# New order of jobs on all engines; the product of input gate and cell gate of the p=4 recurrence on POOL instead of VectorE

## What was changed

The lists of all five engines are replaced by other ones; they hold the same jobs as before, and on POOL 24 new ones, IG. An IG job is the product sigmoid(i) * tanh(gg) of one half of a p=4 step behind the first (3 steps, 2 halves, 4 iterations). VectorE makes it no longer; it multiplies the cell with the forget gate and then waits for POOL's product before it adds. The PSUM banks of TensorE's jobs are new too. The diff, with the lists cut to the first and last lines of some and POOL's whole:

```diff
--- before.py
+++ after.py
 PE_ORDER = """
-    U0@0 U1@1 W@23 Z0@4 Z1@5 U2@6 Y0@7 Y1@0 U3@1 Z2@2 Z3@3 1: U0@4 0: P@5 Y3@6 H1@1 Y2@3 H0@0 H3@2 H2@7 E@51
-    L102@643 L100@027 L101@643 L103@027 1: U1@1 Z0@5 0: L200@643 L201@027 1: Z1@5 Y0@4 0: LN@1 1: U2@6 0: L210@3205
-    L211@1742 1: Y1@6 Z2@0 U3@3 Y2@5 0: L301@714 L300@206 1: Z3@3 2: U0@1 0: L311@5470 L310@2631 1: Y3@5 0:
...
-    L430@5273 N1@1 L431@4602 N2@5 3: H0@7 H2@3 2: N3@1 3: H3@6 2: N0@4 3: H1@0 L100@527 L102@134 L101@605 L103@271
-    L200@340 L201@526 2: GX3@1 GX2@7 GX0@3 GX1@4 3: L210@5026 L211@1453 L301@072 2: Q0@6 Q1@4 V1@1 V0@5 3: L300@370
-    L311@2416 2: SC@7 3: L310@0354 L321@2160 2: AB1@7 AB0@3 3: L320@5162 L400@043 L401@715 2: MW0@6 MW1@2 3:
-    L410@4017 2: O0@3 O2@5 O1@2 3: L411@4601 L420@7324 2: O3@6 3: L421@0175 N0@2 L430@6431 N1@0 L431@7526 N2@4 N3@3
-    GM0@1057 GM1 GM2 GX2 GX1 GX0 GX3 Q0@2 Q1@6 V1@4 V0@3 SC@5 AB1@0 AB0@1 MW1@7 MW0@2 O1@4 O0@6 O2@3 O3@5
+    U0@0 W@12 U1@3 Z0@4 U2@5 Y0@6 Z1@7 U3@0 Z2@1 Y1@2 H0@3 Y2@4 1: U0@7 0: Z3@6 H1@5 Y3@1 H2@0 1: Z0@2 0: P@3 1:
+    U2@4 Y0@6 0: H3@5 E@71 L101@023 L102@465 L100@023 1: U1@4 0: L103@651 L200@702 1: Z2@3 0: L201@651 2: U0@4 0:
+    LN@0 1: Y2@7 0: L210@2356 L211@1032 1: Z1@7 0: L301@564 2: Z0@1 1: U3@0 Y1@3 0: L300@256 L311@4715 1: Z3@0 0:
...
+    L431@2735 L430@0162 N0@7 3: H2@4 H3@3 2: N3@5 3: H1@0 H0@1 L100@627 L102@453 L101@016 L103@274 L200@530 L201@126
+    2: GX2@7 GX0@5 GX1@3 GX3@0 3: L210@1723 L211@4601 2: Q0@7 Q1@2 3: L301@354 2: V1@6 SC@0 V0@1 3: L300@732
+    L311@5461 2: AB0@3 AB1@0 3: L310@7456 2: MW0@1 MW1@2 3: L321@3705 2: O1@4 3: L320@6123 2: O0@7 3: L401@054 2:
+    O2@6 3: L400@123 2: O3@7 3: L411@5406 L410@1237 N1@5 L421@4061 N0@2 L420@3574 N2@0 L431@6123 L430@5740 GM0@1625
+    N3@7 GM1 GM2 GX0 GX3 GX2 GX1 Q1@4 Q0@0 V1@3 V0@7 SC@1 AB0@5 AB1@2 MW1@6 MW0@4 O2@3 O0@0 O1@7 O3@1
 ACT_ORDER = """
...
-    f210 o210 TC210 R210 g211 i211 f211 o211 TC211 g301 i301 o301 R211 TC301 2: Q1 Q0 3: R301 2: V1 3: g300 o300
-    i300 2: V0 3: TC300 g311 i311 f311 R300 o311 TC311 R311 i310 g310 f310 2: SC 3: g321 f321 TC310 i321 o321 o310
-    TC321 R310 R321 g320 i320 f320 o320 TC320 g400 i400 g401 R320 i401 TC400 o400 o401 TC401 2: MW1 MW0 3: i410 g410
-    f410 o410 TC410 i411 g411 f411 2: F0 3: o411 i420 TC411 f420 2: F1 3: o420 g420 2: F2 3: TC420 g421 i421 f421
-    o421 2: F3 3: TC421 i430 g430 f430 o430 A0 TC430 g431 i431 f431 XH0 o431 TC431 A1 XH1 A2 XH2 XH3 GX2 GX1 GX0 GX3
-    Q0 Q1 V1 V0 SC MW1 MW0 F1 F0 F2
+    CA0 CA1 X0 CA2 CA3 X1 W U0 X2 X3 U1 Z0 1: X0 0: U2 Y0 Z1 LW U3 Z2 1: X1 0: Y1 H0 Y2 1: X2 U0 0: Z3 H1 Y3 H2 1:
+    Z0 U2 2: X0 1: Y0 0: H3 i101 g101 o101 i102 g102 o102 i100 g100 o100 TC101 TC100 TC102 R101 R100 R102 i103 g103
...
+    H2 2: A0 3: H3 H1 2: A3 3: H0 i100 g100 o100 i102 TC100 g102 o102 R100 i101 TC102 g101 i103 o101 TC101 R102 g103
+    i200 g200 R101 o200 i201 TC103 2: GX2 3: TC200 2: GX1 3: g201 R200 o103 TC201 2: GX3 3: o201 R103 i210 R201 g210
+    f210 o210 2: GX0 3: TC210 i211 R210 g211 f211 o211 2: Q0 3: TC211 2: Q1 3: i301 g301 o301 R211 TC301 2: V1 3:
+    R301 2: V0 3: g300 i300 2: SC 3: g311 i311 f311 o311 TC300 o300 R300 TC311 i310 R311 f310 g310 o310 2: MW0 3:
+    TC310 2: MW1 3: R310 i321 g321 f321 o321 TC321 R321 i320 g320 f320 o320 2: F1 3: g401 o401 i401 TC320 i400 g400
+    R320 TC401 2: F0 3: TC400 o400 2: F2 3: i411 g411 f411 o411 TC411 i410 g410 f410 2: F3 3: TC410 o410 i421 g421
+    f421 o421 i420 g420 f420 TC421 o420 A1 A0 g431 XH0 TC420 i431 f431 A2 i430 g430 f430 o430 TC431 o431 TC430 XH1
+    XH2 XH3 GX0 GX3 GX2 GX1 Q1 Q0 V1 V0 SC MW1 MW0 F2 F0 F1
 DVE_ORDER = """
...
-    2: GX3 GX1 GX0 GX2 3: C210 S210 D210 C211 S211 C301 D211 S301 2: Q1 Q0 3: D301 C300 S300 C311 D300 S311 2: SCA
-    3: D311 C310 2: SCB 3: C321 S310 2: AB0 3: S321 D310 2: AB1 3: D321 C320 S320 C400 D320 C401 S400 R400 S401 D400
-    2: MW1 MW0 3: R401 C410 D401 2: O0 3: S410 R410 2: VT0 O1 3: D410 2: VT1 3: C411 2: O2 VT2 O3 3: R411 S411 C420
-    D411 2: VT3 3: R420 C421 S420 N0 D420 ST0 S421 R421 C430 N1 D421 ST1 S430 C431 N2 S431 ST2 N3 ST3 A3 XL3 GX2 GX1
-    GX0 GX3 Q0 Q1 SCA SCB AB1 AB0 MW1 MW0 VT1 VT0 VT2 VT3 F3
+    CA0 CA1 CA2 CA3 U0 W Z0 U1 Y0 Z1 YL0 U2 Z2 Y1 LW U3 Y2 YL1 H0 YL2 Z3 KEYS Y3 H1 1: U0 0: YL3 H2 1: Z0 0: P 1: Y0
+    U2 YL0 0: H3 E C102 C101 C100 S101 S100 S102 D101 D100 D102 C103 1: U1 0: S103 1: Z2 0: C200 EA D103 C201 S200
+    S201 D200 D201 1: Y2 YL2 0: C210 2: U0 0: S210 D210 C211 1: Z1 0: S211 2: Z0 0: C301 D211 S301 D301 1: Y1 U3 0:
...
+    2: GX1 3: C201 D200 S103 2: GX3 3: S201 D103 D201 C210 2: GX0 3: S210 D210 C211 2: Q0 3: S211 2: Q1 3: C301 D211
+    S301 2: SCA 3: D301 C300 2: SCB 3: S300 C311 D300 2: AB0 3: S311 2: AB1 3: D311 C310 2: MW0 3: S310 2: MW1 3:
+    D310 C321 2: O1 3: S321 2: VT1 3: D321 C320 2: O0 VT0 O2 3: S320 C401 C400 2: VT2 3: S401 D320 R401 R400 2: O3
+    3: D401 S400 2: VT3 3: D400 C411 S411 R411 D411 C410 N1 ST1 S410 R410 D410 C421 N0 ST0 R421 S421 N2 D421 ST2
+    C420 R420 S420 D420 C431 C430 S431 S430 N3 ST3 A3 XL3 GX0 GX3 GX2 GX1 Q1 Q0 SCA SCB AB0 AB1 MW1 MW0 VT2 VT0 VT1
+    VT3 F3
 POOL_ORDER = """
-    X0 X1 X2 X3 LW 1: X0 X1 X2 0: E 1: X3 2: X0 X1 X2 0: RS0 3: X0 0: RS1 RS2 2: X3 3: X1 0: RS3 G 3: X2 X3 0: RT2
-    RT3 RT0 RT1 1: RS2 RS0 RS1 RS3 G RT1 RT2 RT3 RT0 2: RS1 RS2 RS3 RS0 G RT0 RT1 RT2 RT3 3: RS0 RS1 XL0 RS2 XL1 RS3
-    XL2 RT1 RT0 RT2 RT3
+    X0 X1 X2 X3 1: X0 0: LW 1: X1 X2 2: X0 0: E 2: X2 1: X3 2: X1 0: RS0 2: X3 3: X0 0: RS2 IG411 RS1 IG410 3: X1 0:
+    IG421 IG420 IG431 IG430 RS3 G 3: X3 X2 0: RT2 1: IG411 0: RT0 RT3 1: IG410 0: RT1 1: IG421 IG420 RS2 IG431 RS0
+    IG430 RS1 RS3 G RT3 RT1 RT2 2: IG411 1: RT0 2: IG410 IG421 IG420 IG431 RS1 IG430 RS2 RS0 RS3 G RT1 RT0 RT2 3:
+    IG411 2: RT3 3: IG410 IG421 RS1 IG420 RS0 RS2 XL0 IG431 IG430 XL1 XL2 RS3 RT2 RT0 RT1 RT3
 """
...
-    "x_ready": tally(POOLS, "X"), "rstd1": tally(POOLS, "RS"), "rstd2": tally(POOLS, "RT"),
+    "x_ready": tally(POOLS, "X"), "ig_ready": tally(POOLS, "IG"), "rstd1": tally(POOLS, "RS"), "rstd2": tally(POOLS, "RT"),
...
                     pool.wait_ge(S["x_hi"], N["x_hi"][at, i])
                     pool.tensor_tensor(xs[:, LO, b % 2, :], flat(x_in[:, b % 2]), xs[:, HI, b % 2, :].bitcast(f32),
                                        ALU.subtract).then_inc(S["x_ready"], 1)
+                elif kind == "IG":
+                    p, t, k = ptk(at)
+                    g = gates[:, slot_of(p, k, i), :, 0:width(p, k)]
+                    pool.wait_ge(S["gate_act"], max(ACTED[at, i, n] for n in (GI, GG)))
+                    pool.tensor_tensor(g[:, GI, :], g[:, GI, :], g[:, GG, :], ALU.mult).then_inc(S["ig_ready"], 1)
                 elif kind == "LW":
...
                 if t == 0:
                     TT(c, g[:, GI, :], g[:, GG, :], ALU.mult).then_inc(S["cell_ready"], 1)
                 else:
-                    TT(g[:, GI, :], g[:, GI, :], g[:, GG, :], ALU.mult)
+                    if (at, i) not in N["ig_ready"]:
+                        TT(g[:, GI, :], g[:, GI, :], g[:, GG, :], ALU.mult)
                     dve.wait_ge(S["gate_act"], ACTED[at, i, GF])
                     link(TT(c, g[:, GF, :], c, ALU.mult))
+                    if (at, i) in N["ig_ready"]:
+                        dve.wait_ge(S["ig_ready"], N["ig_ready"][at, i])
                     TT(c, c, g[:, GI, :], ALU.add).then_inc(S["cell_ready"], 1)
 
             def new_state(kind, at, i):
```

More of the change, by code:

```diff
@@ L76 @@
 PE_ORDER = """
-    U0@0 U1@1 W@23 Z0@4 Z1@5 U2@6 Y0@7 Y1@0 U3@1 Z2@2 Z3@3 1: U0@4 0: P@5 Y3@6 H1@1 Y2@3 H0@0 H3@2 H2@7 E@51
-    L102@643 L100@027 L101@643 L103@027 1: U1@1 Z0@5 0: L200@643 L201@027 1: Z1@5 Y0@4 0: LN@1 1: U2@6 0: L210@3205
-    L211@1742 1: Y1@6 Z2@0 U3@3 Y2@5 0: L301@714 L300@206 1: Z3@3 2: U0@1 0: L311@5470 L310@2631 1: Y3@5 0:
-    L321@4702 L320@6315 N0@4 L401@702 2: Z0@3 0: L400@165 2: U2@0 0: N1@7 N2@4 L411@2651 L410@7406 2: U1@2 0:
-    L421@5147 2: Z1@0 0: L420@3612 2: U3@5 0: L431@4073 L430@6125 1: H1@0 H0@4 H2@7 H3@3 2: Y0@1 0: N3@6 2: Z2@2 1:
@@ L82 @@
[L82 to L86, removed]
@@ L87 @@
-    2: L102@130 L200@261 L201@306 L210@1203 3: Y3@5 2: L211@4672 L301@103 3: Y2@5 1: GX0@6 GX2@4 GX1@7 GX3@2 2:
-    L300@103 L311@6415 1: Q0@0 Q1@3 2: L310@2674 1: SC@1 V1@5 2: L321@0362 L320@7451 1: V0@2 AB0@0 AB1@7 2: L400@345
-    1: MW0@6 MW1@1 2: L401@207 L410@3456 1: O2@0 O1@7 2: L411@1234 L420@5607 1: O3@2 2: L421@1346 1: O0@0 2:
-    L430@5273 N1@1 L431@4602 N2@5 3: H0@7 H2@3 2: N3@1 3: H3@6 2: N0@4 3: H1@0 L100@527 L102@134 L101@605 L103@271
-    L200@340 L201@526 2: GX3@1 GX2@7 GX0@3 GX1@4 3: L210@5026 L211@1453 L301@072 2: Q0@6 Q1@4 V1@1 V0@5 3: L300@370
@@ new lines @@
+    LN@0 1: Y2@7 0: L210@2356 L211@1032 1: Z1@7 0: L301@564 2: Z0@1 1: U3@0 Y1@3 0: L300@256 L311@4715 1: Z3@0 0:
+    L310@2634 1: Y3@7 0: L321@1502 L320@6347 N0@5 2: U1@1 0: L401@026 L400@347 N2@5 2: U2@2 Z1@6 0: N1@0 L411@1375
```

(33 more changed lines are left out.)

50 lines of the change are left out of this document (25 added, 25 removed).

## What the kernel has to compute

```python
# block 1: two graph layers, then for p = 1..4 an LSTM over windows of p tokens;
# the last state of a window replaces the window's last token
h = relu(adj @ (x @ Wg0 + bg0))
h = relu(adj @ (h @ Wg1 + bg1))
for p in range(1, 5):
    wins = h[:, :nw * p, :].reshape(Bv * nw, p, Hd)
    # a step: g = x_t @ Wih.T + h @ Whh.T + bias;  i, f, gg, o = split(g)
    #         c = sigmoid(f) * c + sigmoid(i) * tanh(gg);  h = sigmoid(o) * tanh(c)
    last = lstm_last(Wih[p - 1], Whh[p - 1], bih[p - 1], bhh[p - 1], wins)
    h = h.at[:, idx, :].set(last)
x = layernorm(x + h)
# block 2: attention over 256 edges (src, dst), 4 heads
e = einsum(leaky_relu(Xq[:, src] + Xq[:, dst], 0.2), a) + log(adj[src, dst] + 1e-8)
attn = segment_softmax(e, src)
x = layernorm(x + segment_sum(attn * Xv[:, dst], src) @ W_out.T)
```

## Baseline

| what | value |
|---|---|
| time, median of 3 runs | 508.89 us (508.08 to 508.98) |
| the profiled execution: its time, its span | 505.43 us, 503.6 us |
| TensorE busy (matmuls) | 453.4 us, 90% of the span, 2524 matmuls |
| VectorE busy | 383.8 us, 76%, 974 instructions |
| ScalarE busy | 355.6 us, 71%, 733 instructions |
| POOL busy | 93.2 us, 19%, 110 instructions |
| mean granted TensorE clock | 0.975 of full |

### Profiler output for the unedited kernel

How to read it: one execution, slowest core, us unless ns; L and a number is a source line. 1 busy time by engine, 2 the same in 40 slices (tenths; PEclk the granted TensorE clock), 3 DMA queues, 4 the chain that set the end, 5 groups by cost and what they waited for, 6 DMA issues and landing times.

```text
span 503.6 us, 7621 instructions
## 1 busy us (share of the span) xinstructions
PE 453.4 (90%) x2524; PEld 391.6 (78%) x2524; DVE 383.8 (76%) x974; ACT 355.6 (71%) x733; POOL 93.2 (19%) x110
## 2 busy tenths in 40 slices
...
GB/s 236 194 53 46 1 21 107 21 22 3 71 55 0 43 66 0 1 0 2 80 109 43 21 85 0 1 2 104 106 57 70 0 1 0 3 145 24 0 0 83
DMA packets 29386, 23.64 MB, mean 47 GB/s; under 512 B 2546, under 2 KB 25460, under 8 KB 29092
## 3 DMA queue, kind: packets, MB, share of 16 engines
...
...
## 4 chain that ended last, share of the span: by engine, by line
PE 55%; DVE 23%; ACT 11%; issue 5%; DMA 3%; POOL 2%; SPq 0%; POOLq 0%; DVEq 0%; ACTq 0%
PE ps L1009 10%; PE ps L1011 10%; PE ps L1010 10%; PE ps L1065 6%; PE ps L1061 5%; PE ps L1062 5%; ACT gates L576 5%; DVE stats L851 3%; PE ps L1156 2%; PE ps L1201 1%; DVE mv L854 1%; DVE rec L843 1%; DMA x_in<-x 1%; DVE cell L804 1%; DMA res<-adjT 1%
## 5 line engine op out<-in xcount | busy, mean ns | idle before, releaser
L576 ACT ACTIVATE gates<-ps,lbias 128x256 f32<-128x256 f32 (+3 forms) x312 | 160.4, 573 | 28.3 <-PE ps L1065 26.3
L534 POOL TENSOR_TENSOR rstd<-rstd,half_c 128x4 f32<-128x4 f32 x32 | 35.1, 1098 | 293.5 <-DVE rstd L857 293.5
L1009 PE MATMUL ps<-h_t,wl_s 128*128 128x256 f32 (+3 forms) x240 | 81.4, 339 | 1.6 <-DVE h_t L912 1.4
L1010 PE MATMUL ps<-h_t,wl_s 128*128 128x256 f32 (+3 forms) x240 | 79.6, 332 | 0.0
L1011 PE MATMUL ps<-h_t,wl_s 128*128 128x256 f32 (+3 forms) x240 | 79.6, 331 | 0.0
L1061 PE MATMUL ps<-rec,wl_s 128*128 128x256 f32 (+3 forms) x192 | 59.0, 314 | 2.3 <-ACT rec L666 1.4
L654 ACT ACTIVATE gates<-cell 128x512 f32<-128x512 f32 (+2 forms) x88 | 45.2, 523 | 21.1 <-DVE cell L805 15.7
L1065 PE MATMUL ps<-rec,wl_s 128*128 128x256 f32 (+3 forms) x192 | 53.6, 320 | 6.8 <-DVE rec L843 6.7
L1062 PE MATMUL ps<-rec,wl_s 128*128 128x256 f32 (+3 forms) x192 | 58.7, 312 | 0.0
L1009 PEld LDWEIGHTS ps<-h_t,wl_s 128*128 128x128 f32 x240 | 45.7, 191 | 7.4 <-DVE h_t L912 1.9
L584 ACT ACTIVATE res<-res,shift,rstd 128x128 f32<-128x128 f32 x108 | 44.5, 489 | 8.5 <-POOL shift L539 8.5
...
## 6 DMA issues: line engine op xcount, KB each, us to landing
...
```

Of the source, the lines that this page charges most:

```text
L534: pool.tensor_tensor(r, r, half_c[:, 0:1].broadcast_to([128, G]), ALU.pow).then_inc(S[done], 1)
L576: act.activation(gates[:, s, g, 0:w], gate_bank(p, t, k, i, g)[:, 0:w], ACT.Tanh if g == GG else ACT.Sigmoid, bias=lbias[:, 0, p - 1, g:g ...
L1009: mm(o, l[HI], r[HI], start=start, stop=False)
L1010: mm(o, l[HI], r[LO], start=False, stop=False)
```

## A guess before measuring

TensorE, busy 90% of the span, was taken to leave job order little to win, with VectorE setting the pace only in late p=4 stretches: 508.9 - 4.0 = 504.9 us, predicted 505, range 498 to 512, faster with 0.62.

## On the chip

New time over old: 0.985, so faster.

The changed kernel takes 501.27 us (median; 498.86 to 503.06, four runs) against 508.94 us before: a ratio of 0.985, 95% interval 0.9805 to 0.9896, 7.7 us less.

What follows compares the result with a forecast made beforehand.

Steps and rivals of the forecast that it cites:

- the two terms of the sum: Product taken off VectorE in the p=4 stretches, 4.0 us gained; new order of everything else, zero in the mean.
- The product moved off VectorE is worth 4.0 us: Last p=4 stretch, six slots, 2.0 us; the two like it before, counted half, 2.0 us.
- VectorE's multiplication and ScalarE's gate cover POOL's product: In each p=4 step, 0.42 us product and forget gate hide POOL's estimated 0.66 us; chain grows by nothing.
- freed slots: VectorE time freed by the 24 products leaving it: 0.34 us each in the busy stretch, about 8.2 us.
- The other side comes from POOL's in-order queue: Last steps' products wait behind POOL's power operations, about 1 us a step; with less lucky order 512 us; slower 0.28.
- The new order is zero in the mean: New order of all other jobs, whole kernel: zero in the mean, several us of scatter either way.

Runs made afterwards that it cites:

- a mixed order: Old lists up to iteration 0's last graph layer, then the changed kernel's lists: 508.97 us with the product on POOL, 505.41 us with it back on VectorE.
- the new start alone: Against the kernel before: new lists up to iteration 0's last graph layer, then the old order, product on VectorE; 505.47 us, ratio 0.9919.
- the new rest alone: Against the changed kernel: old lists up to iteration 0's last graph layer, product back on VectorE; 505.41 us, ratio 0.993 against the kernel before.

## Looking back

### Why the prediction was right in its total and wrong in its terms

The forecast was 505 us, faster. The measured 501.3 us lies in the stated range and in the stated direction, and 7.7 us were gained where 4 were forecast. But the two terms of the sum were both wrong: 4.0 us of gain were forecast for the product, which costs 3.3 to 4.1, and nothing for the new order, which gains 11.5. That their sum lies near the forecast is luck.

**The main cause.** The new order alone makes the kernel faster by 11.5 us (497.2 us against 508.7 with the product left on VectorE), and the product on POOL costs 4.1 of them. Without the new order of the first 50 us, and all else as changed, the kernel took 509.0 us: nothing is left of the gain. There, before, TensorE had waited 5.0 us for low parts of the input from POOL (2.1 us at the very start, where ScalarE's list put the input behind two adjacency parts more, and 2.8 us where POOL's list put it behind a 5.7 us weight split) and 1.5 us for low parts from VectorE, and then ran at a granted clock of 0.66 from 35 to 40 us, where six matmuls took 0.20 us more each; in the changed kernel these waits are 0.7 and 0.4 us and the clock is 1.00. The difference, 5.4 us of waits and 1.2 us of clock, is the 6.6 us that the changed kernel is ahead after 65 us.

**"The product moved off VectorE is worth 4.0 us": wrong in sign.** Moved by itself in the old order, it made the kernel 3.3 us slower (512.0 us against 508.7); taken back in the new order it made it 4.1 us faster (497.2 against 501.3), and in a mixed order 3.6 us faster (505.4 against 509.0). The step that failed is the claim that VectorE's multiplication and ScalarE's gate cover POOL's product, so that a step's chain grows by nothing while POOL is free. POOL's product (0.73 us at least, 0.78 us in the mean, where I estimated 0.66) and VectorE's multiplication of two SBUF operands do not run at the same time: with the product on POOL in the old order the multiplication took 545 ns in the mean instead of 419, 0.56 to 0.96 us in the ten steps of 24 where it began inside a product, and the additions waited 5.4 us for POOL. That is 8.4 us, against 8.2 us of freed slots. VectorE had nothing left over, and the chain that TensorE waits for, from the last gate on ScalarE to the new cell, went from 1.43 to 1.76 us in the mean of the 24 steps. In the new order the additions hardly waited (0.7 us in all), but VectorE's operations grew by nearly the 8.2 us freed: it was busy only 0.7 us less with the product on POOL than with the product back on it. There that chain grew by less, from 1.82 to 1.91 us, 2.1 us in 24 steps, and the kernel by 4.1; which waits make the rest was not followed.

**"The other side comes from POOL's in-order queue": right, and about half of the mechanism.** The forecast feared products stuck behind 1.1 us power operations, at about 1 us each. With the product on POOL in the old order the additions waited for it six times. In four of these waits (1.24, 1.25, 0.85 and 0.70 us, 4.0 of the 5.4) the two gates were ready 0.5 to 3.7 us before the product began, and POOL was at a power operation or its list held the product behind one. The other two waits, 1.4 us, and the 3.0 us of stretched multiplications needed no queue. In the changed kernel one addition waited, 0.7 us.

**"The new order is zero in the mean": wrong by 11.5 us.** The forecast itself named the 4.4 us that TensorE idled from 25 to 50 us, and then gave the change nothing for them. The old list was there to be read against the new one: in the old one the weight split stands ahead of iteration 1's input on POOL, and two adjacency parts ahead of the first input on ScalarE; in the new one they do not. With these two moves made inside the old start, and the edge keys on VectorE put later, the kernel took 504.1 us instead of 509.0, against 501.3 with the whole new start: 4.9 of 7.7 us, of which the traces show 3.4. What the new start gives beyond that was not isolated.

**Start and rest are worth more together than apart.** With the product on VectorE, the new start alone gives 3.2 us, the new rest alone 3.3 us, both 11.5 us, 5.0 us more than the sum. Part of that is shown: behind the new start the old rest lets TensorE idle 3.6 us from 50 to 100 us, where the new rest lets it idle not at all. Which places of the rest give the remainder was not isolated.
